# Gate pipeline: three groups of stores go to ScalarE's queue, and one fetch changes its place in SyncE's queue

**Profile.** How to read it: one execution, slowest core, us unless ns; L and a number is a source line. 1 busy time by engine, 2 the same in 40 slices (tenths; PEclk the granted TensorE clock), 3 DMA queues, 4 the chain that set the end, 5 groups by cost and what they waited for, 6 DMA issues and landing times. The chain is left out here.

```text
span 11139.2 us, 226466 instructions
## 1 busy us (share of the span) xinstructions
PE 9225.2 (83%) x74360; PEld 5744.1 (52%) x74361; DVE 7022.1 (63%) x9766; ACT 5822.8 (52%) x7867; POOL 2899.5 (26%) x1766
## 2 busy tenths in 40 slices
PE   9888879888894899999999957999999999427527
PEld 6777765544541455555555523555555555226426
DVE  0776648777783677777676735777777777241242
ACT  2222222222221787777787736888888888221221
POOL 0000013333331333333333312333333433000000
PEclk9556679999996999999999968999999999668769
DMA  4222225555557223222222234233223223313415
GB/s 121 74 78 87 83 84 151 148 147 149 147 153 168 74 78 79 73 76 77 74 78 74 78 75 113 78 80 82 78 79 82 78 78 78 74 39 124 135 45 165
DMA packets 1467390, 1068.06 MB, mean 96 GB/s; under 512 B 963318, under 2 KB 1159238, under 8 KB 1466202
## 3 DMA queue, kind: packets, MB, share of 16 engines
q1 hardware_dynamic: 1446364, 1026.72, 34.5%
q10 hardware_dynamic: 20480, 33.57, 0.9%
HBM read 765.02 MB, written 227.71 MB: 89 GB/s over the span
## 5 line engine op out<-in xcount | busy, mean ns | idle before, releaser
L1597 DVE SCALAR_TENSOR_TENSOR sa_prod<-sa_group,sa_hat_y 120x1536 f32<-120x1536 f32 x1024 | 1795.3, 1753 | 1290.4 <-PE sa_group L1318 1286.1
L1521 POOL TENSOR_TENSOR sa_moved<-sa_moved,sa_hat_y 120x1536 f32<-120x1536 f32 x512 | 1767.5, 3452 | 2513.8 <-ACT sa_moved L1409 2513.8
L1318 PE MATMUL sa_group<-sa_hat_x,sm_sel 32*120 32x512 f32 x9216 | 1760.8, 646 | 102.1 <-issue 88.7
L1356 PEld LDWEIGHTS sa_result<-sa_prod,sa_table 120*64 120x64 f32 x24576 | 1334.4, 137 | 587.5 <-issue 391.7
L1356 PE MATMUL sa_result<-sa_prod,sa_table 120*64 120x128 f32 x24576 | 1554.9, 276 | 0.0
L1462 ACT ACTIVATE sa_far<-sa_xy,sa_node_x 96x512 f32<-96x512 f32 x1548 | 1022.5, 708 | 0.0
L1409 ACT ACTIVATE sa_moved<-sa_group 120x1536 f32<-120x1536 f32 x512 | 742.9, 1451 | 502.9 <-PE sa_group L1318 502.9
L1586 DVE SCALAR_TENSOR_TENSOR sa_hat_x<-sa_far,sa_slope 96x1024 f32<-96x1024 f32 x772 | 933.9, 1210 | 0.1
L282 PE MATMUL pr_ppr<-pr_wc,pr_xs 64*128 64x128 f32 x4096 | 780.9, 434 | 149.0 <-DVE pr_pre L337 144.7
L1467 ACT ACTIVATE sa_slope<-sa_far,sa_slow_end 96x1024 f32<-96x1024 f32 x774 | 890.0, 1150 | 25.3
L1311 PE MATMUL sa_group<-sm_z,sm_om_w 97*96 97x512 f32 x1548 | 782.4, 645 | 77.5 <-DMA sm_om_w<-low_om_scratch 77.5
(11 more groups left out here) (330 smaller groups left out, 13286.3 us busy)
## 6 DMA issues: line engine op xcount, KB each, us to landing
sa_table<-table_scratch SPq DMA_DIRECT2D x774, 360.0 KB
pr_xs<-in_x SPq DMA_DIRECT2D x512, 128.0 KB, 2.6
ge_xd<-ge_x1T SPq DMA_DIRECT2D x512, 128.0 KB, 2.4
table_scratch<-su_wide SPq DMA_DIRECT2D x72, 648.0 KB
sm_z<-xr_scratch SPq DMA_DIRECT2D x262, 128.0 KB
sa_xa<-xr_scratch SPq DMA_DIRECT2D x258, 128.0 KB, 3.1
sa_xa<-x_scratch SPq DMA_DIRECT2D x258, 128.0 KB, 3.1
st_xs<-in_x SPq DMA_DIRECT2D x256, 128.0 KB, 2.6
```

The source lines that it names most:

```text
L1318: last = nc.tensor.matmul(group[0:KROWS, g, third, :], sel[strip, :], src(strip), start=True, stop=True)
L1356: last = nc.tensor.matmul(result[C * half:C * half + C, u, 0, P * (k % 2):P * (k % 2) + P], table[:, u, third, 2 * k + j, :], tokens[:, k] ...
L1521: pool.tensor_tensor(moved[:, k], moved[:, k], hat_y[:, u], ALU.mult).then_inc(prod_pool, 1)
L1597: nc.vector.scalar_tensor_tensor(out=prod[:, k].rearrange("p t n -> p (t n)"), in0=group[0:KROWS, g].rearrange("p t n -> p (t n)"), scalar ...
```

**Timings so far.**

| | before |
|---|---|
| median of 3 runs | 11292.89 us |
| all runs | 11132.73, 11292.89, 11309.18 us |
| the profiled execution | 11141.08 us |
| its span | 11139.2 us |
| its mean granted TensorE clock | 0.877 |
| PE busy, whole span | 9225.2 us (83%) |
| DVE busy, whole span | 7022.1 us (63%) |
| ACT busy, whole span | 5822.8 us (52%) |
| POOL busy, whole span | 2899.5 us (26%) |

**Computes.**

```python
x = jnp.transpose(i, (0, 2, 3, 1))
x = _ln(x, ln_in_w, ln_in_b)
...
g = jax.nn.sigmoid(x @ W_g + b_g)
t = jnp.einsum('bikc,bjkc->bijc', a, b)
out = g * (_ln(t, ln_out_w, ln_out_b) @ W_i + b_i)
...
router_probs = jax.nn.softmax(x @ router_w + router_b, axis=-1)
top_p, top_i = jax.lax.top_k(router_probs, K)
top_p = top_p / jnp.sum(top_p, axis=-1, keepdims=True)
expert_out = jnp.einsum('bnd,edc->bnec', x, expert_w) + expert_b
gathered = jnp.take_along_axis(expert_out, top_i[..., None], axis=2)
return jnp.einsum('bnk,bnkc->bnc', top_p, gathered)
```

**Modification.** Four groups of DMAs move. The store of xr goes to the front of ScalarE's slot, the store of x2 behind ScalarE's square of the centred x2, the store of the weight rows behind ScalarE's copy that makes them. The fetch of rows4 stays on SyncE and goes ahead of the copies of x1. ScalarE's slots in the loop are now each wrapped in a loop of one pass. SyncE waits on `zeroed` again in each slot, and some of its wait values are put in registers ahead of the waits.

```diff
--- before.py
+++ after.py
@@ -528,56 +528,48 @@
             for half in range(2):
                 sp.dma_start(ts[halves[half], 0, :], at_step(t_src, 0, half)).then_inc(ts_in[0], 16)
 
+            def known(t, value):
+                return value if value is None or not t.looped else sp.to_reg(value)
+
             def slot(t):
                 if scaling_group(t) and phase_of(t) == 1:
                     wait(sp, rrow_ready, groups_before(t, SCALED))
                     sp.dma_start(scratch["rrow"][t.j // 4 % 3], rrow[:, :]).then_inc(rrow_out, 16)
-                if t.has(D_FETCH):
-                    u = (t.j - D_FETCH) % 2
-                    sp.wait_ge(rows_ready, t.count(D_FETCH))
-                    wait(sp, rows_in[u], t.count(D_FETCH, 2, 2, 64))
-                    sp.dma_start(scratch["rows"][u], rows[:, u, :]).then_inc(rows_out[u], 16)
                 if t.has(2):
                     u = (t.j - 2) % 4
+                    sp.wait_ge(zeroed, 4)
                     wait(sp, x1_ready, t.count(2, 4))
                     for half in range(2):
                         sp.dma_start(xs[halves[half], u, :], at_step(x_src, t.step(2), half)).then_inc(xs_in[u], 16)
                 if t.has(-1):
                     u = (t.j + 1) % 6
+                    sp.wait_ge(zeroed, 4)
                     wait(sp, z_mm, t.count(-1, 6))
                     for half in range(2):
                         sp.dma_start(ts[halves[half], u, :], at_step(t_src, t.step(-1), half)).then_inc(ts_in[u], 16)
                 if t.has(D_FETCH):
                     u = (t.j - D_FETCH) % 2
-                    sp.wait_ge(x1_ready, t.count(D_FETCH))
-                    wait(sp, weighed, t.count(D_FETCH, 2, 1, 8))
+                    there, read = known(t, t.count(D_FETCH, 0, 2, 16)), known(t, t.count(D_FETCH, 2, 1, 4))
+                    sp.wait_ge(rows_out[u], there)
+                    wait(sp, e_mm, read)
+                    src = scratch["rows"][u].rearrange("(q r) n -> r q n", q=4)
+                    for copy in range(4):
+                        sp.dma_start(rows4[32 * copy:32 * copy + 32, u, :].rearrange("r (q n) -> r q n", q=4), src).then_inc(rows_in[u], 16)
+                if t.has(D_FETCH):
+                    u = (t.j - D_FETCH) % 2
+                    there, read = known(t, t.count(D_FETCH)), known(t, t.count(D_FETCH, 2, 1, 8))
+                    sp.wait_ge(x1_ready, there)
+                    wait(sp, weighed, read)
                     for half in range(2):
                         for copy in range(2):
                             sp.dma_start(xd[halves[copy], u, half, :], x1T[halves[half], (t.j - D_FETCH) % CYCLE, :]).then_inc(xd_in[u], 16)
-                if t.has(D_CENTRE2):
-                    u = (t.j - D_CENTRE2) % 2
-                    sp.wait_ge(x2_ready, t.count(D_CENTRE2))
-                    wait(sp, x2_out[u], t.count(D_CENTRE2, 2, 2, 32))
-                    for half in range(2):
-                        sp.dma_start(at_step(scratch["x2"], t.step(D_CENTRE2), half),
-                                     x2T[halves[half], (t.j - D_CENTRE2) % CYCLE, :]).then_inc(x2_out[u], 16)
-                if t.has(D_SCALE + 1):
-                    u = (t.j - D_SCALE - 1) % 3
-                    sp.wait_ge(xr_ready, t.count(D_SCALE + 1))
-                    for half in range(2):
-                        sp.dma_start(at_step(scratch["xr"], t.step(D_SCALE + 1), half), xr[halves[half], u, :]).then_inc(xr_out[u], 16)
-                if t.has(D_FETCH):
-                    u = (t.j - D_FETCH) % 2
-                    sp.wait_ge(rows_out[u], t.count(D_FETCH, 0, 2, 16))
-                    wait(sp, e_mm, t.count(D_FETCH, 2, 1, 4))
-                    src = scratch["rows"][u].rearrange("(q r) n -> r q n", q=4)
-                    for copy in range(4):
-                        sp.dma_start(rows4[32 * copy:32 * copy + 32, u, :].rearrange("r (q n) -> r q n", q=4), src).then_inc(rows_in[u], 16)
                 if t.has(D_SCALE - 1):
                     u = (t.j - D_SCALE + 1) % 2
                     made = t.j - 5
-                    wait(sp, rrow_out, 16 * (made // 4 - SCALED + 1) + 16 * (CYCLE // 4) * t.turn)
-                    wait(sp, xr_ready, t.count(D_SCALE - 1, 2))
+                    there = known(t, 16 * (made // 4 - SCALED + 1) + 16 * (CYCLE // 4) * t.turn)
+                    read = known(t, t.count(D_SCALE - 1, 2))
+                    wait(sp, rrow_out, there)
+                    wait(sp, xr_ready, read)
                     src = scratch["rrow"][(made // 4 + 1) % 3].rearrange("(u q h) n -> u h q n", u=4, q=4)[made % 4]
                     for half in range(2):
                         sp.dma_start(r2s[halves[half], u, :].rearrange("p (q n) -> p q n", q=4),
@@ -755,11 +747,20 @@
             whole = lambda at: bank[:, at, :].rearrange("p (a k c) -> p a k c", a=1, c=C)
 
             def slot(t):
+                if t.has(D_SCALE + 1):
+                    u = (t.j - D_SCALE - 1) % 3
+                    act.wait_ge(xr_ready, t.count(D_SCALE + 1))
+                    for half in range(2):
+                        act.dma_start(at_step(scratch["xr"], t.step(D_SCALE + 1), half), xr[halves[half], u, :]).then_inc(xr_out[u], 16)
                 if t.has(D_GATE):
                     act.wait_ge(g_biased, t.count(D_GATE))
                     nc.scalar.activation(gate[:, :, :], gate[:, :, :], ACT.Sigmoid).then_inc(gated, 1)
                 if t.has(D_CENTRE2):
                     square(t, D_CENTRE2, K2, whole(S0), x2_centred, x2_reduced, x2_squared)
+                    wait(act, x2_out[(t.j - D_CENTRE2) % 2], t.count(D_CENTRE2, 2, 2, 32))
+                    for half in range(2):
+                        act.dma_start(at_step(scratch["x2"], t.step(D_CENTRE2), half),
+                                      x2T[halves[half], (t.j - D_CENTRE2) % CYCLE, :]).then_inc(x2_out[(t.j - D_CENTRE2) % 2], 16)
                 if t.has(0):
                     square(t, 0, KT, whole(S2), t_centred, t_reduced, t_squared)
                 if choosing(t) and phase_of(t) == 3:
@@ -776,6 +777,9 @@
                     act.wait_ge(w_turned, t.count(D_ROWS))
                     wait(act, rows_out[u], t.count(D_ROWS, 2, 2, 16))
                     nc.scalar.activation(rows[:, u, :], bank[:, S0, 0:P], ACT.Copy).then_inc(rows_ready, 1)
+                    act.wait_ge(rows_ready, t.count(D_ROWS))
+                    wait(act, rows_in[u], t.count(D_ROWS, 2, 2, 64))
+                    act.dma_start(scratch["rows"][u], rows[:, u, :]).then_inc(rows_out[u], 16)
                 if phase_of(t) == 0 and scaling_group(t):
                     act.wait_ge(r_turned, groups_before(t, SCALED))
                     if t.j // 4 > SCALED + 1:
@@ -798,7 +802,7 @@
                         last = nc.scalar.activation(sd[:, kind, :], var[:, kind, :], ACT.Sqrt, bias=eps[:, kind // 2:kind // 2 + 1], scale=1.0 / C)
                     last.then_inc(rooted, 1)
 
-            run(act, slot)
+            run(act, slot, apart=True)
 
         @block.vector
         def _(dve):
```

**Outcome.** The edit saved 0.59% of the run time.

| | before | after |
|---|---|---|
| median | 11296.82 us (11132.73 to 11309.18, 5 runs) | 11072.74 us (11059.18 to 11271.73, 5 runs) |
| ratio after to before | | 0.9941, 95% interval 0.9926 to 0.9955 |
| first to last x2 add, one profiled execution each | 1784.8 us | 1737.7 us |

What follows compares the result with a forecast made beforehand. SyncE's queue set the gate pipeline's pace, with TensorE the new bound; about 90 us of rows4 waits gone less some 10 us of ScalarE delays took 11292.89 to 11213 us, likeliest 11200 us, range 11040 to 11280 us.

Steps and rivals of the forecast that it cites:

- SyncE's queue sets the pace in the gate pipeline: In a gate pipeline slot, SyncE issues 17 DMAs one after the other, 13.76 us a slot; moving stores frees 3.9 us.
- TensorE's waits for rows4: Before the spread, in 57 of 128 slots, 92.6 us on weight loads; about 90 us of waits would go.
- ScalarE's delays: In the gate pipeline, 2.7 us more in each ScalarE slot fits; some 10 us of the gain come back.
- The store of x2 would delay the square of t: On ScalarE, the x2 store delays its square of t by about 1.2 us, mostly in slack.
- The net of -80 us: For the gate pipeline: about 90 us of rows4 waits go, some 10 us come back through ScalarE's delays.
- At most 171 us could come off: TensorE, busy for 1618.6 of 1790 us in the gate pipeline, is the new bound, so at most 171 us go.
- The time, 11200 us: Whole kernel: likeliest case 11200 us, range 11040 to 11280 us, from a median of 11292.89 us.
- The way to the other side: ScalarE's stores and loops hold back VectorE and TensorE: 2 us in 128 slots, about 11460 us; slower by over 2%: 0.04.

**Why the prediction was right, and where a term was off.**

The main cause of the measured 0.6% is that SyncE issues fewer DMAs in a slot of the hardware loop. Before, that queue issued 19 DMAs (20 in every fourth slot) one behind the other and needed 14.76 us for them in an average looped slot, of which it waited 0.12 us (10.4 us over 84 slots), so the slots could not be shorter. After, with 14 DMAs, a looped slot took 14.09 us and the queue waited for 286.2 us in all. With the stores moved and nothing reordered, the time from the first to the last x2 add of the gate pipeline (the stretch, below) fell from 1784.8 us to 1736.2 us (after the whole change 1737.7 us). With the fetch moved ahead and no store moved, it stayed at 1784.0 us. The gain would be 81.9 us instead of 47.1 us but for one of the three moved stores, that of the weight rows, which holds ScalarE up ahead of work that TensorE and VectorE wait for.

- **SyncE's queue sets the pace in the gate pipeline.** Right, though the prediction counted 17 DMAs in a slot where there are 19; its sum went by times and not by the count. The Trainium skill, "DMA: Bandwidth & Descriptors", section "Issuing engines are not separate DMA queues", says that starting DMAs from several engines saves only the time it takes a sequencer to start them, which is usually small beside the transfer. The trace agrees that this time is what was saved: the DMA engines' busy share was 0.57 before and 0.56 after. Of one DMA it is small (0.5 us to issue a store of x2 before, 2.3 us from issue to landing), but 19 of them in a slot, with the gaps between them, were the whole slot.
- **TensorE's waits for rows4, the fetched weight rows (92.6 us at the weight loads, 81.6 us at the matmuls) would vanish, by fewer stores and by the earlier fetch, and their 90 us would be the gain.** They did vanish, but the earlier fetch had no part in the gain. Alone it cut the matmuls' wait from 81.6 to 18.0 us and moved the lateness to the copies of x1, for which VectorE then waited 105.6 us, and the stretch stayed; on top of the moved stores it added nothing (1737.7 us with it, 1736.2 us without). So a wait that goes is not time that is gained while the queue needs as long for a slot.
- **ScalarE's delays would cost some 10 us.** This is the term of the sum that was mis-sized: the store of the weight rows alone costs 34.8 us. With it back on SyncE and the other two on ScalarE the stretch was 1702.9 us instead of 1737.7 us. The prediction counted ScalarE's free time, 1301 of 1790 us, and looked only at the store of x2. It did not ask what comes right behind each issue. The store of the weight rows stands behind a wait for its own copy and ahead of the row scales and the square roots. These came 0.7 to 0.8 us later, and once in four slots TensorE and VectorE have nothing else to do than wait for them: 22.7 us for the row scales against 1.1 us, 21.1 us for the roots against 6.0 us.
- **The store of x2 would delay the square of t mostly in slack.** Right: with x2 and xr both on ScalarE the stretch was 1702.9 us, with xr alone 1707.8 us.
- **The net of -80 us.** The stretch gave -47.1 us, and the ratio stands for about -66 us (50 to 82 us by its interval) of the whole run. With the store of the weight rows left on SyncE the stretch gave 81.9 us, near the 80 us forecast, but not as it was added up: 90 us had been the waits of one fetch and not what a shorter queue gives, so that this number came close is in part luck. That the ratio shows some 19 us more than the stretch is not settled: code behind the gate pipeline that is the same in all kernels took 7662 to 7696 us in these profiles, so single profiles of it can't carry such a difference, and the ratio has a single run before on its one side.
- **At most 171 us could come off, as TensorE is busy for 1618.6 of 1790 us.** It holds: the best of the runs took off 81.9 us. A looped slot took 13.80 us there, against 13.30 us for the written-out ones. TensorE's busy time was no fixed floor, though: in the stretch it fell from 1614.4 to 1592.9 us with as many matmuls.
- **The time, 11200 us.** The measured median was 11072.74 us, inside the forecast range of 11040 to 11280 us but 127 us below its likeliest case. The forecast took 80 us from a median of 11292.89 us; the medians then differed by 224 us, more than the change did, which by the ratio was worth about 66 us. All five runs of the changed kernel (11059.18 to 11271.73 us) lie in that range, so that the median does too says little for the sum behind it.
- **The way to the other side, 2 us lost on ScalarE in every slot.** It did not come about: the waits that the store of the weight rows causes are 35.8 us over 32 row scale copies, 1.1 us once in four slots.

**What to carry to other kernels.**

An issuing queue can be the bottleneck while its DMAs, the DMA engines and every compute engine have time to spare: add up its issue times and gaps over one slot and compare with the slot, and if they are equal, take DMAs away rather than reorder them, as the order only chooses who waits. Take away just enough: one pair of stores brought 77 of the 82 us that two pairs brought. On the engine that receives them, the place matters more than its free time. Put an issue where the engine waits anyway, its data being ready a slot earlier, and not behind its own producer and ahead of work that others wait for.

**What the runs showed of the hardware that was not expected.**

A small DMA of 64 KB cost ScalarE more than its issue. The issue lasted 0.34 us, yet with the store of the weight rows on ScalarE the next activation started 0.96 us behind the start of the copy that makes them, against 0.15 us with the store on SyncE. There the two activations overlapped (2589.53 is before 2589.38 + 0.27). With the store, the issue began 0.11 us behind the copy's end (2725.63 to 2725.74), and the activation 0.24 us behind the issue's (2726.08 to 2726.32). How much of this the wait for the copy alone would cost was not measured; taking away the loop around each slot gave back 0.12 us of it.

The store of xr behind a table load cost nothing: it was issued from 2727.60 to 2728.76 while ScalarE loaded its table (1.28 us from 2727.06) and went on with the roots at 2728.36.

The same DMAs filled the queue in the hardware loop and not ahead of it. In the kernel before, the queue issued the store of xr 0.04 us behind that of x2 in a written-out slot (1868.97 to 1869.01), and 0.51 us behind it in a looped one (2738.52 to 2739.03). From the first store to the end of the fetch of the row scales the written-out slot needed 12.02 us (1861.70 to 1873.72) and the looped one 13.30 us (2730.43 to 2743.73), and only in the loop did the queue hardly wait. What fills the gaps was not isolated.
